# A spectral GNN and LSTM kernel: weight split, Householder columns and sign operations on other engines and in other places

## The diff under test

GpSimd no longer splits the weights: ScalarE makes the high part and its small copy, TensorE forms the low part as weights minus the high part in PSUM, and ScalarE copies it out. In the Householder step ScalarE makes y_scaled and pab from PSUM, and the row scaled by tau, in place of two VectorE operations and one of GpSimd. The sums and squares of the rows of x move from ScalarE to VectorE's bn_stats, one row in each step. The first feed round goes ahead of the index product on TensorE. The sign operations, except those for the energies, move from ahead of the refinement into its rounds, and each round has one comparison less and R formed later.

```diff
--- before.py
+++ after.py
@@ constants
-SUMS_FROM = 14
-FACTORS_AT = 36
+STATS_FROM, STATS_ALL_FROM = 2, 16
+VARIANCE_AT, EARLY_ROWS = STEPS - 8, STEPS - 16
+FACTORS_AT = 10
@@ GpSimd, each Householder step k, and the weight split
                 pool.tensor_scalar(tx, V[:, k:k + 1], tau, None, ALU.mult).then_inc(tx_ready, 1)
-                pool.tensor_scalar(txx, V[:, k:k + 1], tau, tau, ALU.mult, ALU.mult).then_inc(txx_ready, 1)
...
-            gp.wait_ge(weights_scaled, SPLIT_BLOCKS // 4)
-            pool.tensor_copy(w_hi, scaled_weights).then_inc(weights_split, 1)
-            gp.wait_ge(weights_split, 1)
-            pool.tensor_tensor(w_lo, scaled_weights, w_hi, ALU.subtract).then_inc(weights_split, 1)
-            pool.tensor_scalar(w_hi_small, w_hi, 1.0 / LO_SCALE, None, ALU.mult).then_inc(weights_split, 1)
@@ ScalarE, each Householder step k (sum_row and square_row go)
                 A_.activation(inv_below, below[:, w:w + 1], ACT.Copy, scale=inv_sigmas[:, k:k + 1]).then_inc(inv_below_ready, 1)
+                act.wait_ge(inv_below_ready, k + 1)
+                act.wait_ge(col_psum, k + 1)
+                A_.activation(y_scaled, bank[2][:, 0:1], ACT.Identity, bias=ident_tiny[:, w + 1:w + 2], scale=inv_below).then_inc(ysc_ready, 1)
+                act.wait_ge(ab_ready, k + 1)
+                A_.activation(pab, bank[2][:, 0:1], ACT.Identity, bias=ab).then_inc(pab_ready, 1)
+                act.wait_ge(tau_ready, k + 1)
+                A_.activation(x_row_tau[:, w + 1:N], x_row[:, w + 1:N], ACT.Copy, scale=taus[:, k:k + 1]).then_inc(xrt_ready, 1)
                 setup_act(k)
-                row = 2 * (k - SUMS_FROM)
...
-                if 0 <= row < NB:
-                    sum_row(row)
-                    sum_row(row + 1)
-                if row >= NB:
-                    square_row(row - NB)
-                    square_row(row + 1 - NB)
@@ ScalarE, behind the Householder steps
-            for b in range(2 * (STEPS - SUMS_FROM) - NB, NB):
-                square_row(b)
-            act.wait_ge(row_squared, NB)
+            act.wait_ge(row_var_ready, 2)
             ln_std(0, NB)
...
-            act.wait_ge(weights_split, 2)
+            act.wait_ge(weights_scaled, SPLIT_BLOCKS // 4)
+            A_.copy(w_hi, scaled_weights).then_inc(weights_split, 1)
+            act.wait_ge(weights_split, 1)
+            A_.activation(w_hi_small, w_hi, ACT.Copy, scale=1.0 / LO_SCALE).then_inc(weights_split, 1)
+            for i in range(SPLIT // CW):
+                act.wait_ge(low_psum, i + 1)
+                A_.copy(w_lo[:, i * CW:(i + 1) * CW], bank[i % 2][:, :]).then_inc(weights_split, 1)
             act.wait_ge(ln_scales, 2)
@@ TensorE, between the Q product and the refinement (feed(it) is the loop body of before)
-            pe.wait_ge(index_sum_ready, 1)
-            mm(bank[2][:, 0:1], B, ones[:, 0:1]).then_inc(index_ready, 1)
-            with pe.Fori(0, CHUNKS // 2) as it:
+            pe.wait_ge(weights_split, 1)
+            pe.wait_ge(fwd_pivot, 1)
+            for i in range(SPLIT // CW):
+                if i >= 2:
+                    pe.wait_ge(weights_split, i + 1)
+                mm(bank[i % 2][:, :], ident[:, 0:N], scaled_weights[:, i * CW:(i + 1) * CW], stop=False)
+                mm(bank[i % 2][:, :], neg_ident16[:, :], w_hi[:, i * CW:(i + 1) * CW], start=False).then_inc(low_psum, 1)
+
+            def feed(it):
...
+            feed(0)
+            pe.wait_ge(index_sum_ready, 1)
+            mm(bank[2][:, 0:1], B, ones[:, 0:1]).then_inc(index_ready, 1)
+            with pe.Fori(1, CHUNKS // 2) as it:
+                feed(it)
@@ VectorE, each Householder step k
-                dve.wait_ge(row_copied, k + 1)
                 dve.wait_ge(norm_ready, k + 1)
...
-                dve.wait_ge(col_psum, k + 1)
-                scaled_done = ops(D.tensor_scalar(y_scaled, p_colx, inv_below, ident_tiny[:, w + 1:w + 2], ALU.mult, ALU.add))
                 dve.wait_ge(tau_ready, k + 1)
                 q_done = ops(stt(q_col, x_col, tau, inv_below, ALU.mult, ALU.mult))
-                dve.wait_ge(ab_ready, k + 1)
-                tzc_done = ops(stt(tzc, p_colx, ab, tau, ALU.add, ALU.mult))
-                dve.wait_ge(m_ready, k + 1)
-                after(max(q_done, scaled_done))
+                after(q_done)
+                dve.wait_ge(ysc_ready, k + 1)
                 stt(x_col, q_col, m_col, y_scaled, ALU.mult, ALU.subtract).then_inc(x_ready, 1)
...
-                dve.wait_ge(txx_ready, k + 1)
+                dve.wait_ge(xrt_ready, k + 1)
                 after(k_done)
-                tu_done = ops(stt(tu, txx, k_col, tzc, ALU.mult, ALU.subtract))
+                tu_done = ops(stt(tu, tx, k_col, pab, ALU.mult, ALU.subtract))
                 after(tu_done)
-                stt(A[:, w + 1:N], x_row[:, w + 1:N], tu, B[:, w + 1:N], ALU.mult, ALU.subtract).then_inc(a_ready, 1)
+                stt(A[:, w + 1:N], x_row_tau[:, w + 1:N], tu, B[:, w + 1:N], ALU.mult, ALU.subtract).then_inc(a_ready, 1)
+                if k == STATS_FROM:
+                    dve.wait_ge(x_first_loaded, 16)
+                if k == STATS_ALL_FROM:
+                    dve.wait_ge(x_loaded, 16 * (LOAD_PARTS - 1))
+                if k >= STATS_FROM:
+                    row_statistics(k - STATS_FROM)
+                if VARIANCE_AT <= k < VARIANCE_AT + 5:
+                    row_variance(k - VARIANCE_AT, 0, EARLY_ROWS)
                 setup_dve(k)
+            for b in range(STEPS - STATS_FROM, NB):
+                row_statistics(b)
+            for op in range(5):
+                row_variance(op, EARLY_ROWS, NB)
@@ VectorE, refinement round r
-                then_refine(stt(R, p_x, -1.0, ident[:, 0:N], ALU.mult, ALU.add))
...
                 D.tensor_tensor(lam_col, c(1), c(2), ALU.mult).then_inc(lam_ready, 1)
+                then(stt(R, p_x, -1.0, ident[:, 0:N], ALU.mult, ALU.add))
+                signs_while_diagonal(r)
                 dve.wait_ge(lam_row, r + 1)
...
-                then_refine(D.tensor_scalar(scratch, scratch, CLOSE, None, ALU.is_le))
-                then_refine(D.tensor_tensor(gap, gap, scratch, ALU.add))
+                then(stt(gap, scratch, CLOSE, gap, ALU.is_le, ALU.add))
...
-                then_refine(D.tensor_tensor(gap, gap, scratch, ALU.mult))
+                then(stt(gap, scratch, CLOSE, gap, ALU.is_le, ALU.mult))
                 D.tensor_tensor(E, B, gap, ALU.add).then_inc(e_ready, 1)
+                signs_while_correction(r)
                 dve.wait_ge(correction_psum, r * 2 + 2)
```

More of the change, by code:

```diff
@@ L141, in build_program @@
         ident16 = ctx.enter_context(nc.sbuf_tensor("ident16", [N, 2 * N], F16))
+        neg_ident16 = ctx.enter_context(nc.sbuf_tensor("neg_ident16", [N, N], F16))
         ident = sb("ident", [N, N + 2])
@@ L164, in build_program @@
         level_masks = sb("level_masks", [N, LEVELS * N])
-        neg_mean = sb("neg_mean", [N, NB])
         step_cols = sb("step_cols", [N, 12])
-        sigma, inv_below, y_scaled, den, m_col, q_col, tzc, k_col, tu = (step_cols[:, i:i + 1] for i in range(9))
-        late_cols = sb("late_cols", [N, 4])
-        tx, txx, ab, flip_col = (late_cols[:, i:i + 1] for i in range(4))
+        sigma, inv_below, y_scaled, den, m_col, q_col, pab, k_col, tu = (step_cols[:, i:i + 1] for i in range(9))
+        late_cols = sb("late_cols", [N, 3])
+        tx, ab, flip_col = (late_cols[:, i:i + 1] for i in range(3))
         w_sums = sb("w_sums", [N, W_SUMS])
@@ L176, in build_program @@
         normal, turned = normal_turned[:, 0:2 * CW], normal_turned[:, 2 * CW:4 * CW]
+        x_row_tau = turned[:, 0:N]
         pack_tile = sb("pack_tile", [N, 4 * CW])
@@ L249, in build_program @@
         row_copied, norm_ready, inv_sigma_ready, v_ready = sem("row_copied"), sem("norm_ready"), sem("inv_sigma_ready"), sem("v_ready")
-        tau_ready, tx_ready, txx_ready, ab_ready = sem("tau_ready"), sem("tx_ready"), sem("txx_ready"), sem("ab_ready")
-        inv_below_ready, row_summed = sem("inv_below_ready"), sem("row_summed")
+        tau_ready, tx_ready, ab_ready = sem("tau_ready"), sem("tx_ready"), sem("ab_ready")
+        ysc_ready, pab_ready, xrt_ready = sem("ysc_ready"), sem("pab_ready"), sem("xrt_ready")
+        x_first_loaded, row_stats, row_var_ready = sem("x_first_loaded"), sem("row_stats"), sem("row_var_ready")
+        inv_below_ready = sem("inv_below_ready")
         beta_ready, m_ready = sem("beta_ready"), sem("m_ready")
-        row_squared, pool_step, mean_ready, tri_ready = sem("row_squared"), sem("pool_step"), sem("mean_ready"), sem("tri_ready")
+        pool_step, tri_ready = sem("pool_step"), sem("tri_ready")
         taus_ready, gram_psum1, gram_copied, levels_ready = sem("taus_ready"), sem("gram_psum1"), sem("gram_copied"), sem("levels_ready")
@@ L259, in build_program @@
         ln_var_ready, ln_std_ready, ln_scales, ln1_done = sem("ln_var_ready"), sem("ln_std_ready"), sem("ln_scales"), sem("ln1_done")
```

(152 more changed lines are left out.)

## The computation

```
h = relu(layernorm(x));  x = x + L0(h, adj)      # x: [128 batches, 128 nodes, 128], adj: [128, 128]
h = relu(layernorm(x));  x = x + L1(h, adj)

L0: deg = adj.sum(0) + adj.sum(1) - diag(adj);  L = D^-1/2 (diag(deg) - adj) D^-1/2
    _, U = eigh(L)
    agg = einsum('mn,bnd->bmd', U.T, h);  out = relu(agg @ W1 + b1) @ W2 + b2
    return einsum('nm,bmd->bnd', U, out)
L1: h = relu(adj (x @ Wg0 + bg0));  h = relu(adj (h @ Wg1 + bg1))
    for p in 1..4:   # windows of p nodes; the last node of each becomes the LSTM's last state
        h[:, p-1::p] = lstm_last(Wih[p-1], Whh[p-1], bih[p-1], bhh[p-1], windows of p nodes)
    return h
```

## The kernel as it stood

| | before |
|---|---|
| median of 3 runs | 1351.11 us |
| profiled execution | 1350.27 us, span 1348.6 us |
| PE busy | 1112.0 us (82%) |
| DVE busy | 1085.9 us (81%) |
| ACT busy | 811.7 us (60%) |
| POOL busy | 170.6 us (13%) |
| chain that ended last | DVE 41%, PE 38%, ACT 13%, issue 7% |

### Its profile

The page is one execution under the profiler, slowest core; times in us unless marked ns, Lnnn a source line. Parts: engine busy times, 40 slices in busy tenths (PEclk is TensorE's granted clock), DMA queues, the critical chain, the costliest instruction groups (busy, mean ns, idle before and its releaser), DMA issues.

```text
span 1348.6 us, 21370 instructions
## 1 busy us (share of the span) xinstructions
PE 1112.0 (82%) x5298; PEld 738.4 (55%) x5298; DVE 1085.9 (81%) x4252; ACT 811.7 (60%) x2043; POOL 170.6 (13%) x477
## 2 busy tenths in 40 slices
PE   5888888777741656449999999999999999899997
PEld 4666676666631555428878884333333444544444
DVE  6888888888899999856895666887777777678887
ACT  2344444444541676302247668887779999897884
POOL 4333333333450000002200000000000000000000
PEclk9999999999995576659999999999999999999999
DMA  8200000000000000000000000000000000002113
GB/s 242 81 1 1 1 1 1 1 1 1 1 1 0 0 0 0 0 0 0 0 1 0 0 0 0 0 0 0 0 0 0 0 0 0 1 1 60 34 47 109
DMA packets 23039, 19.94 MB, mean 15 GB/s; under 512 B 788, under 2 KB 17848, under 8 KB 22968
## 3 DMA queue, kind: packets, MB, share of 16 engines
q1 hardware_dynamic: 22968, 19.22, 5.1%
HBM read 10.83 MB, written 8.39 MB: 14 GB/s over the span
## 4 chain that ended last, share of the span: by engine, by line
DVE 41%; PE 38%; ACT 13%; issue 7%; DVEq 1%; ACTq 0%; POOL 0%; POOLq 0%
PE bank L666 38%; DVE work L935 15%; ACT work L630 7%; DVE step_cols L935 3%; DVE step_cols L1042 2%; ACT work L638 2%; DVE work L1109 2%; ACT work L494 2%; DVE work L1111 2%; DVE work L1034 1%; DVE work L1359 1%; DVE H L1378 1%; DVE work L1365 1%; DVE work L1363 1%; DVE H L935 1%
## 5 line engine op out<-in xcount | busy, mean ns | idle before, releaser
L666 PE MATMUL bank<-work 128*128 128x1 f32 (+46 forms) x1050 | 291.3, 409 | 76.3 <-DVE work L935 52.3
L666 PEld LDWEIGHTS bank<-work 128*128 128x128 f32 x1050 | 241.1, 317 | 128.6 <-DVE work L935 114.1
L935 DVE SCALAR_TENSOR_TENSOR work<-work 128x12 f32<-128x12 f32 (+5 forms) x718 | 241.9, 366 | 79.6 <-ACT work L638 75.4
L630 ACT ACTIVATE work<-bank,bias_cols,sign_tmp 128x512 f32<-128x512 f32 (+2 forms) x364 | 248.6, 760 | 31.0 <-PE bank L666 30.6
L666 PE MATMUL bank<-work,split_weights 128*128 128x512 f16 (+2 forms) x768 | 172.4, 371 | 5.4 <-DVE work L1378 4.3
L666 PEld LDWEIGHTS bank<-work,split_weights 128*128 128x128 f16 x768 | 71.6, 98 | 94.3 <-DVE work L1378 10.3
L494 ACT COPY work<-bank 128x128 f32<-128x128 f32 (+63 forms) x127 | 27.2, 214 | 156.0 <-PE bank L666 156.0
L638 ACT ACTIVATE work<-work 128x512 f32<-128x512 f32 (+2 forms) x132 | 81.5, 622 | 51.9 <-DVE work L1365 26.9
L935 DVE SCALAR_TENSOR_TENSOR work<-work,step_cols 128x1 int32<-128x1 int32 x252 | 56.1, 223 | 51.8 <-ACT step_cols L497 47.1
L666 PE MATMUL bank<-H,split_weights 128*128 x336 | 81.3, 393 | 8.4 <-ACT work L630 6.3
L666 PE MATMUL bank<-pack_tile,split_weights 128*128 128x512 f16 x360 | 82.5, 379 | 4.5 <-ACT work L630 4.5
(11 more groups left out here) (316 smaller groups left out, 2167.2 us busy)
## 6 DMA issues: line engine op xcount, KB each, us to landing
out_dram<-X SPq DMA_DIRECT2D x32, 256.0 KB, 2.3
w<-in_L_gnn_W_dram SPq DMA_DIRECT2D x2, 64.0 KB
wg<-in_L_gnn_Wg_dram SPq DMA_DIRECT2D x2, 64.0 KB
X<-in_x_dram SPq DMA_DIRECT2D x8, 0.5 KB, 10.8
adj_s<-in_adj_dram SPq DMA_DIRECT2D x1, 64.0 KB, 1.9
bias_rows<-in_L_gnn_b_dram SPq DMA_DIRECT2D x2, 0.5 KB
bias_rows<-in_L_gnn_bg_dram SPq DMA_DIRECT2D x2, 0.5 KB
bias_rows<-in_L_gnn_bih_dram SPq DMA_DIRECT2D x1, 8.0 KB
```

The lines of the kernel that those rows point to most:

```text
L630: A_.activation(unit(gate_slot[a][gi], z), unit(bank[4 * a + gi], z), GATE_FUNC[gi], bias=bias_cols[:, c:c + 1], scale=1.0 if p == 1 else ...
L666: return T.matmul(dst, lhsT, rhs, start=kw.get("start", True), stop=kw.get("stop", True))
L935: return D.scalar_tensor_tensor(dst, in0, scalar, in1, op0, op1)
```

## A guess before measuring

VectorE was taken as the bound in three stretches ahead of the LSTM. Split -14, Householder steps -25, refinement -6 and last statistics +1.5 sum to -43.5 us: likeliest 1307.5 us, range 1291 to 1325.

## Measured

The edit saved 2.7% of the run time.

The changed kernel takes 1314.48 us (median of four runs, 1314.31 to 1314.80) against 1350.61 us for the kernel before in the same job: a ratio of 0.9732, 95% interval 0.9721 to 0.9744, or 36.1 us less. The profiled execution has a span of 1312.6 us against 1348.6. Of the nine runs of the kernel before beside the last two experiments one took 1822.97 us at a granted clock of 0.644; without it their median is 1350.86 us instead of 1350.96, and differences from it are 0.1 us smaller.

A forecast was written before the change was run, and what follows sets the result against it.

The forecast's parts named there:

- the three stretches: Ahead of the LSTM, where VectorE is the bound: weight split beside eigenvalue counting, Householder steps, refinement; 14, 25 and 6 us.
- the gain from the columns: Householder steps: two VectorE operations go to ScalarE, 0.2 us falls out of each of 126 steps, 25 us.
- the refinement rounds: Refinement: shorter rounds give 2 us more, besides the sign operations' 4 us.
- Weight split on GpSimd: Eigenvalue counting: GpSimd's split slows VectorE's multiply-adds; moving it to ScalarE and TensorE gives back 14 us.
- the feed loop: Loop ended 0.5 us ahead of VectorE; with its first round ahead of the index product it should end in time again.
- The step that failed: Householder steps: 0.2 us less in each of 126, provided ScalarE delivers three columns in time.
- Sign operations: Ahead of the refinement, 5.5 us in the chain before U is copied; most move into TensorE waits, about 4 us.
- Behind the Householder loop: After the Householder loop: the last row statistics cost 1.5 us.

The follow-up runs named there:

- the last two experiments: Kernel before with only VectorE's row_copied wait dropped: 1344.97 us; changed kernel with all Householder columns and that wait put back: 1332.82 us.

## Looking back

### Why the prediction was right, and where its terms were off

The forecast was 1307.5 us, 43.5 us less; measured were 36.1 less. The kernel got faster mainly because its Householder steps became shorter (19.5 us, of it 18.3 from columns moved off VectorE and one wait dropped) and because GpSimd no longer stops VectorE while it splits weights (14.2 us). The direction and the three stretches were right; the gain from the columns was forecast at twice what it was, and the refinement rounds were over-sized. That the total came so near is in part luck: about 6 us of the steps' gain came from the dropped wait, which the forecast didn't have.

**Weight split on GpSimd: forecast 14 us, measured 14.2.** This part is shown. With the split alone put back on GpSimd the changed kernel took 1328.68 us instead of 1314.48. VectorE's multiply-adds with two tensors in SBUF stood still while a GpSimd pass over 3072 columns ran: a pair took 12.10 us instead of 0.37, in this run and in the kernel before alike. With each pass cut into 24 short operations the loss was 4.5 us, though GpSimd was busy 28.1 us instead of 16.7, so the amount of data does not set the loss. All of that loss fell beside the first two passes, where a multiply-add took 324 ns on average instead of 225; beside the third, cut short, it kept its 225, and why is open. The Trainium skill (SBUF — State Buffer, "Who interferes with whom") states that a VectorE instruction with two SBUF inputs contends with a GpSimd instruction that reads SBUF, and calls this an exclusive lock. The whole passes agree: the multiply-adds beside the cast and the subtraction each ended 0.03 us after the pass; the third pass, by the records, let VectorE go 1.7 us before its own end. The short third pass shows no such stop of VectorE; its own operations took longer, 13.0 us instead of 8.0, so there it may have been GpSimd that waited, which no run here shows.

At its new place the move does not show in the time: ScalarE needs 2.74 us for the cast and 2.76 for the scaled copy of 3072 columns, and the feed loop that waits for them, forecast to end just in time, ended at 517.5 us, 10 us ahead of VectorE. Its first round now goes ahead of the index product, and ScalarE's longest idle stretch in the loop fell from 22.36 us to 8.24.

**Householder steps: forecast 25 us from the columns, measured 19.5 in all, of which the columns are about 12.5.** With all columns put back the changed kernel took 1326.98 us, 12.5 more. The step that failed is the size of 0.2 us in each of 126 steps, with ScalarE's columns taken to be in time. By the starts of the steps the columns gave 0.19 us each in the first 30 and 0.06 to 0.09 later. The forecast counted operations leaving VectorE, but as soon as they leave, another loop sets the step, and ScalarE's y_scaled stands in it. In the chain of the kernel after, the square root of the norm appears in 19 of 125 steps, all but one of them among the first 30, and y_scaled in 97. The chain of waits of the kernel before in a middle step, where it goes over the copied row:

```profile
151.52 0.23 ACT work L494
151.74 0.08 ACT step_cols L497
```

and of the kernel after, one step:

```profile
141.36 0.31 DVE work L925
...
141.72 1.03 PE bank L646 x4
...
142.83 0.36 ACT step_cols L481
...
143.29 0.22 DVE work L925
...
144.00 0.31 DVE work L925
```

From the update of A (141.36) the chain goes to TensorE's products with A (1.03 us, and as much at 311.44 us, where far less of the rows is left), to ScalarE's y_scaled (0.36 us), to x_col (143.29) and by three short operations (left out here, as are the gaps of issue) to the next update of A (144.00): 2.64 us. The copied row and its norm do not appear. This loop loads the whole of A as weights whatever the width of the remaining rows, so the period hardly falls: the kernel after goes from a median of 2.71 us in the first 30 steps to 2.57 in the last 35, the kernel before from 2.91 to 2.64. The gain of the whole change is 0.20 us in wide steps and 0.07 in narrow ones, not 0.2 throughout.

The run with y_scaled alone back on VectorE agrees: it lost 0.11 us a step in the first 30 and under 0.02 from step 60 on, 5.2 us in all, where 0.19 for each operation would make 24. In that run ScalarE's second column was also made to wait for VectorE's y_scaled, so 5.2 us is not the price of the one operation by itself.

**The dropped wait: not in the forecast, measured 6.0 us.** VectorE waited for the copied row and then for the norm that ScalarE signals right after it. Whenever the second was met, the first was too, and yet dropping it alone from the kernel before took it from 1350.96 to 1344.97 us. In the chain the step from the square root to beta fell from 0.10 us to 0.02. It did so in every step, but 4.5 of the 6.2 us by which the steps became shorter lie between steps 30 and 90; elsewhere the step stayed nearly as long, so another path must be about as long there. With columns and wait both put back, the changed kernel took 1332.82 us, 18.3 us more; the row statistics and the halved block copies, which stay changed in its steps, leave them at 349.0 us against 349.9 before. So moving the statistics from ScalarE to VectorE gave at most 0.9 us in the steps and cost nothing that shows. What the wait alone is worth in the changed kernel, with the columns on ScalarE, was not run, so the parting into 12.5 and 6 holds in this order only. The Trainium skill (Perfetto Trace Analysis, "Identifying Dependency Chains") says that an instruction waiting on several engines may get extra wait instructions inserted ahead of it. Here both waits were for one engine, and the trace shows an extra queue step too.

**Sign operations: forecast 4 us, read 4.1 from the traces.** In the kernel before, VectorE began to copy U 5.8 us after it began to copy y, now 1.7; the operations sit in waits for TensorE. This was not run by itself.

**Refinement rounds: forecast 2 us, read 0.5.** The term was over-sized: R and one comparison leave the chain, but only the comparison shortened the round. These are the chain of one round before, where R is the row of L935, then after, from the product of U to the column that the eigenvalue needs:

```profile
576.41 1.21 PE bank L666 x4
577.63 0.29 DVE work L938
577.97 0.30 DVE work L935
578.29 0.17 DVE small L1269
...
578.50 0.29 DVE work L938
```

```profile
540.71 1.96 PE bank L646 x6
...
542.80 0.29 DVE work L928
```

Before, it is 2.09 us from the start of the products to that column, 578.50 - 576.41; after, 542.80 - 540.71 = 2.09 as well. Without R in the way VectorE waits for TensorE's next product instead (1.96 us for six parts, not 1.21 for four). What remains is the comparison that fell out: 9.50 us a round on average instead of 9.62, with 9.58 in the first round, where four sign operations don't quite fit their gap.

**Behind the Householder loop: forecast 1.5 us lost, read 2.1.** The last row statistics and their variance take 4.0 us there (347.42 to 351.42 us). One sum of 18 elements in them met a GpSimd operation that reads SBUF (timeline of the kernel after; its neighbours take 0.19):

```profile
349.16 2.07 POOL L398 TENSOR_TENSOR level_masks<-level_masks,work 128x896 f32<-128x896 f32 x1 [0.82 <-ACT work L493]
349.18 2.10 DVE L1022 TENSOR_TENSOR ln_mean<-ln_stats 128x18 f32<-128x18 f32 x1
351.31 0.19 DVE L1024 TENSOR_TENSOR ln_var<-ln_var,ln_stats 128x18 f32<-128x18 f32 x1
```

That meeting is not a new loss: before, the same GpSimd operation met a VectorE product over 128x768, which took 2.81 us and takes 0.96 now.

```profile
368.65 2.07 POOL L401 TENSOR_TENSOR level_masks<-level_masks,work 128x896 f32<-128x896 f32 x1 [0.76 <-ACT work L517]
368.73 2.81 DVE L1099 TENSOR_TENSOR work<-work 128x768 f32<-128x768 f32 x1
```

The account: 18.3 (columns and wait) + 14.2 (split) + 4.1 + 0.5 - 2.1 = 35.0 of 36.1 us; the 0.9 us by which the steps with the statistics are shorter than before lies in the rest. The first two are runs, the others are read from the traces.

### What to carry to other kernels

When an off-path GpSimd pass reads SBUF beside a VectorE stage that sets the end, look at the mean time of VectorE's two-input operations there; if it jumps, move the pass to another engine, or cut it into short operations (here 4.5 us of loss instead of 14.2). In a loop over several engines, write down the second-longest loop before pricing an operation that leaves the longest: the gain ends where they meet, and it changes with the width of the work. Drop waits that a later wait on the same engine already covers; it pays where that handover sets the pace.

### What the runs showed of the hardware

A wait that is always met, placed ahead of another, lengthened the handover from ScalarE to VectorE from 0.03 to 0.10 us in every step; dropping it gave 6.0 us in 126 steps. An addition over 128x18 elements on VectorE took 2.10 us beside one GpSimd operation, against 0.19 for the additions before and behind it. VectorE's reciprocals, which read one tensor, kept their 0.20 to 0.22 us while GpSimd's short casts and subtractions ran one behind another, when the multiply-adds rose from 225 to 324 ns on average. Beside 24 short GpSimd operations that multiply float16 by a constant the multiply-adds kept their 225 ns, whereas the same pass in one operation held one of them for 6.3 us.
